# Attention projection of a three-layer block: per tile in the loop, or in batches behind it

## The diff under test

The projection of layer c (`c1`, `c2`) leaves the loop body. The loop keeps, for each tile, the mean and the two scale factors of the normalisation (`kept`). From the last body on, tiles are normalised again from `x_all` (`c_z`), transposed, scaled, split into high and low parts (`zt`, `c_low`), and multiplied for four tiles (512 columns) and then three tiles (384 columns) at once, in three fp32r products with split weights; the last tile is made by itself (`c2_last`) with sums of two halves. The trip of queries, keys and values through memory is gone: heads are written from PSUM to their places (`cq` on ScalarE, `ckv` and `last_heads` on VectorE). In the loop, the output projection of layer b (`b6`) of tile `i - 1` moves into body `i`, the value projection is cut in two around `a4`, `a1` and `a2` of tile `i + 2` move into body `i`, and the other engines' orders follow. The first expert's weights are loaded when the heads of all tiles are multiplied, not in the loop's last tiles.

```diff
             def a5(n):
                 wait(pe, "a_t4e", n + 1)
-                wait(pe, "c_qe", n - 1)
...
-            def b2v(n):
+            def b2v_begin(n):
                 wait(pe, "b_x2", n)
-                qkv(2).then_inc(s["b_v"], 1)
+                qkv(2, range(3))
+
+            def b2v_end(n):
+                qkv(2, range(3, DK)).then_inc(s["b_v"], 1)
...
+            def c2(batch, o):
+
+                n = 6 * batch + o
...
+                dst = (psA0, psA1)[n % 2][:, 0:(4 - batch) * P]
+                c = slice(o * P, (o + 1) * P)
+                for k in range(DK):
+                    nc.tensor.matmul(dst, WfqHi[:, k, c], z4hi[batch][:, k, :], start=(k == 0), stop=False)
+                    nc.tensor.matmul(dst, WfqHi[:, k, c], z4lo[batch][:, k, :], start=False, stop=False)
+                    last = nc.tensor.matmul(dst, WfqLo[:, k, c], z4hi[batch][:, k, :], start=False, stop=(k == DK - 1))
+                last.then_inc(s["c_mm"], 1)
...
             def body(i, first=False, last=False):
-
                 b1(i)
...
                 else:
-                    a2(i + 1)
-                b2qk(i)
-                first or c1(i - 1)
-                a3(i + 1), b2v(i)
-                first or c2q(i - 1)
-                a4(i + 1), b3(i), a5(i + 1), b4(i), a6(i + 1)
-                first or c2kv(i - 1, psA0)
-                b5(i)
+                    b6(i - 1)
+                b2qk(i), a3(i + 1)
+                last or a1(i + 2)
+                b2v_begin(i), a4(i + 1), b2v_end(i), a5(i + 1), b3(i), a6(i + 1)
+                if last:
+                    c1(0)
+                else:
+                    a2(i + 2, range(1))
+                b4(i)
...
-                a7(i + 1)
+                if last:
+                    c1(1)
+                a7(i + 1), b5(i)
+                last or a2(i + 2, range(1, DK))
...
-                b6(i)
-                last or a1(i + 2)
...
-            b1(n), b2qk(n), c1(n - 1), b2v(n), c2q(n - 1), b3(n), c2kv(n - 1, psA0), b4(n), b5(n), b6(n), c1(n)
...
+            c1(2), b6(n - 1), b1(n), c1(3)
+            b2qk(n), b2v_begin(n), b2v_end(n)
+            c2(0, 0), c1(4), c2(0, 1), b3(n), c2(0, 2), c1(5), b4(n), c2(0, 3), b5(n), c1(6), c2(0, 4), b6(n)
+            c2(0, 5), c2(1, 0), c1(7), c2(1, 1), c2(1, 2), c2(1, 3), c2(1, 4), c2(1, 5)
...
+            c2_last(psB2, (4, 5)).then_inc(s["c_last"], 1)
+            c2_last(psB0, (0, 1))
+            c2_last(psB1, (2, 3)).then_inc(s["c_last"], 1)
```

On VectorE the body and the tail become:

```diff
                 b_low(i)
-                first or c_norm(i - 1)
+                first or (b_out(i - 1), c_norm(i - 1))
                 last or a_norm(i + 2)
...
-                b_rope(i), a_score(i + 1), b_feat(i), a_rsum(i + 1)
+                first or c_keep(i - 1)
+                b_turn(i), a_score(i + 1), b_rope(i), a_rsum(i + 1), b_feat(i)
                 last or a_rowc(i + 2)
-                first or c_query(i - 1)
-                b_state(i), b_div(i), a_low(i + 1), b_lin_low(i)
+                if last:
+                    c_z(0), c_z(1), weights_c(0, 3)
+                b_state(i), a_low(i + 1)
...
-                a_out(i + 1), b_norm(i + 1), b_out(i)
+                b_div(i)
+                if last:
+                    c_low(0)
+                a_out(i + 1), b_norm(i + 1, lin=i)
...
+            c_z(2), c_low(1), b_low(n), c_z(3), b_out(n - 1), c_norm(n - 1), c_low(2), weights_c(3, 6), c_keep(n - 1), c_z(4)
+            c_low(3), b_turn(n), b_rope(n), c_z(5), b_feat(n), c_low(4), b_state(n), c_z(6), b_div(n)
+            c_low(5), b_lin_low(n), c_low(6)
+            dve.wait_ge(s["a_o"], NT)
+            ckv(0, 0), b_out(n), c_norm(n), c_keep(n), c_z(n)
+            ckv(0, 1), c_low(n)
...
+            ckv(1, 0), ckv(1, 1), last_heads()
```

More of the change, by code:

```diff
@@ L109, in build @@
         WfqT = wloop[:, 0:3072].rearrange("p (k n) -> p k n", k=DK)
+        WfqHi = over("WfqHi", "stream", 0, [DK, D + 2 * P])
+        WfqLo = over("WfqLo", "wloop", 0, [DK, D + 2 * P])
         Wout = wloop[:, 3072:5120].rearrange("p (k n) -> p k n", k=DK)
@@ L154, in build @@
         Wk = qbuf[:, 2048:4096].rearrange("p (k n) -> p k n", k=DK)
-        q_tile = [qbuf[:, n * D:(n + 1) * D] for n in (NT - 2, NT - 1)]
-        qT = qbuf[:, 0:4096].rearrange("p (c b) -> p b c", b=B)
+        qT = qbuf[:, 0:4096].rearrange("p (b c) -> p b c", b=B)
         WvHi = over("WvHi", "qbuf", 0, [DK, D])
@@ L180, in build @@
         sb("opThi_place", [P, D])
-        z2, _, z4, qfT, kv_stage, z4T = (stageB[:, i, :] for i in range(6))
+        z2, _, _, qfT, zeros, _ = (stageB[:, i, :] for i in range(6))
+        linThi, linTlo = over("linThi", "stageB", D, [D]), over("linTlo", "stageB", 5 * D, [D])
+        z4 = [stageB[:, 2, :], stage[:, 0, :]]
+        z4T = [stageB[:, 4, :], stage[:, 1, :]]
+        z4hi = [over("z4hi0", "stream", 4096, [DK, 4 * P]), over("z4hi1", "scratch", 0, [DK, 3 * P])]
+        z4lo = [over("z4lo0", "stream", 6144, [DK, 4 * P]), over("z4lo1", "stage", 2 * D, [DK, 3 * P])]
+        z4both = over("z4both", "stage", 5 * D, [DK, 2 * P])
         opThi = over("opThi", "opThi_place", 0, [D])
@@ L188, in build @@
         bvb = sb("bvb", [P, D])
-        zeros = kv_stage
-        kv_tile = [kv_stage[:, 2 * i * NB * B:2 * (i + 1) * NB * B].rearrange("p (w s b) -> p w s b", w=2, b=B) for i in range(2)]
+        kv_last = products[:, 0:2 * P].rearrange("p (w t) -> p w t", w=2)
         cst = sb("cst", [P, C_END])
@@ L296, in spread, with steps, heads_t, z4_part @@
             return t.unsqueeze(2).broadcast_to([P, CP * KVH, S])
[L298 to L304, removed]
+        def steps(batch):
+            return slice((0, 8, 14)[batch], (8, 14, 16)[batch])
+        def heads_t(src, n):
+            return src.rearrange("p (s b) -> p b s", b=B).unsqueeze(2).broadcast_to([P, B, KVH, n])
+        def z4_part(hi, lo, t):
+            if t < 7:
+                at = slice((t % 4) * P, (t % 4) * P + P)
+                return (hi, lo)[0][t // 4][:, :, at], (hi, lo)[1][t // 4][:, :, at]
+            return z4both[:, :, 0:P], z4both[:, :, P:2 * P]
         @block_.sync
@@ L343, in _ @@
-            sp.dma_start(acc[ROWS:ROWS + P, :], zeros).then_inc(s["kv_moved"], 16)
-            sp.dma_start(acc[ROWS + P:ROWS + CAP, :], zeros[0:REM, :]).then_inc(s["kv_moved"], 16)
-            sp.dma_start(WrT[:, :, :], wrouter).then_inc(s["q_moved"], 16)
+                         zeros[:, 0:DW - D].unsqueeze(1).broadcast_to([P, SLOTS // P, DW - D])).then_inc(s["zeroed"], 16)
+            sp.dma_start(acc[ROWS:ROWS + P, :], zeros).then_inc(s["zeroed"], 16)
+            sp.dma_start(acc[ROWS + P:ROWS + CAP, :], zeros[0:REM, :]).then_inc(s["zeroed"], 16)
@@ L346, in _ @@
+            sp.dma_start(WrT[:, :, :], wrouter).then_inc(s["wr_in"], 16)
             load_tile(2)
[L348 to L353, removed]
@@ L355, in _ @@
             with sp.Fori(3, NT) as m:
                 load_tile(m)
[L357 to L371, removed]
             sp.wait_ge(s["b_v"], NT)
             sp.dma_start(WprojT, wproj).then_inc(s["wlate_in"], 16)
-            sp.wait_ge(s["d_keys"], 1)
+            sp.wait_ge(s["c_last"], 2)
+            sp.dma_start(W1[0], w1[0].rearrange("p (k f) -> p k f", k=DK)).then_inc(s["w1_in0"], 16)
@@ L464, in u_row, with a2 @@
                 last.then_inc(s["p_vec"], 1)
-            def a2(n):
+            def a2(n, parts=range(DK)):
                 wait(pe, "a_t1e", n + 1)
-                for et in range(DK):
+                for et in parts:
                     for k in range(DK):
@@ L472, in a2 @@
                                                 z1T[:, k * P:(k + 1) * P], start=(k == 0), stop=(k == DK - 1))
-                last.then_inc(s["a_q"], 1)
+                if DK - 1 in parts:
+                    last.then_inc(s["a_q"], 1)
             def a3(n):
@@ L521, in b1, with qkv @@
                 transposes(psTb, z2).then_inc(s["b_t1"], 1)
-            def qkv(w):
+            def qkv(w, pieces=range(DK)):
                 c = slice(w * D, (w + 1) * D)
-                for k in range(DK):
+                for k in pieces:
                     hi, lo = opThi[:, k * P:(k + 1) * P], opTlo[:, k * P:(k + 1) * P]
@@ L574, in b6 @@
                 last.then_inc(s["b_w"], 1)
[L577 to L582, removed]
-                    for k in range(DK):
-                        last = nc.tensor.matmul(dst[:, j * P:(j + 1) * P], WfqT[:, k, o * P:(o + 1) * P],
-                                                z4T[:, k * P:(k + 1) * P], start=(k == 0), stop=(k == DK - 1))
-                last.then_inc(s[event], 1)
@@ L588, in c2q, with c1 @@
[L588 to L594, removed]
+            def c1(t):
+                wait(pe, "c_z", t + 1)
+                if t == 0:
+                    wait(pe, "a_t6e", NT - 1)
+                wait(pe, "c_t1e", t)
+                transposes(psTa, z4[t % 2]).then_inc(s["c_t1"], 1)
+            def c2(batch, o):
+                n = 6 * batch + o
```

(168 more changed lines are left out.)

27 lines of the change are left out of this document (9 added, 18 removed).

## The computation

```python
x = x + xattn(layernorm(x), ctx, ctx, side, ...)       # "a" in the kernel
x = x + linear_attn(layernorm(x), W_qkv, W_out)        # "b"
x = x + ffn(layernorm(x), ...)                         # "c", "d", "e" and the experts
...
def ffn(hidden, ...):                                   # S=16, B=64, H=512
    ln1 = layernorm(hidden, ln1_weight, ln1_bias)
    qkv = einsum('sbh,oh->sbo', ln1, qkv_weight)        # 16 query heads, 4 key and 4 value heads of 32
    q, k, v = ...                                       # k, v repeated for 4 query heads each
    scores = einsum('qbhd,kbhd->bhqk', q, k) / sqrt(32) # causal, then softmax over 16 positions
    attn_out = einsum('bhqk,kbhd->qbhd', softmax(scores), v)
    hidden = hidden + attn_out @ proj_weight.T
    ...                                                 # router, 2 of 16 experts, gather and sum
```

## Baseline

| what | value |
|---|---|
| measured time, median of 3 runs | 741.51 us (737.25 to 741.55) |
| the profiled execution's own time | 746.49 us |
| its span | 744.6 us |
| PE, DVE, ACT, POOL busy | 683.1, 431.2, 294.8, 110.8 us |
| mean granted TensorE clock | 0.956 |
| first matmul of the scores (L655) | 356.0 us |

### One profiled run, no edit

How to read it: one execution, slowest core, us unless ns; L and a number is a source line. 1 busy time by engine, 2 the same in 40 slices (tenths; PEclk the granted TensorE clock), 3 DMA queues, 4 the chain that set the end, 5 groups by cost and what they waited for, 6 DMA issues and landing times.

```text
span 744.6 us, 11875 instructions
## 1 busy us (share of the span) xinstructions
PE 683.1 (92%) x4303; PEld 540.6 (73%) x4303; DVE 431.2 (58%) x1023; ACT 294.8 (40%) x687; POOL 110.8 (15%) x114
## 2 busy tenths in 40 slices
PE   6978899999999999866967939899999999999998
PEld 3736577777777686755856839688878888888885
DVE  0057664545555544444566764587776766677773
ACT  0252422223232222182372323366555555666650
POOL 0021010101101010000202327031111112211110
PEclk9999999999999999996989958999999999999999
DMA  8969924343333330713000085798888888888835
GB/s 300 418 244 379 313 86 176 113 148 127 134 127 134 127 135 15 247 56 114 1 1 1 13 342 197 217 323 290 285 278 296 300 283 267 280 297 301 284 66 184
DMA packets 37128, 147.01 MB, mean 197 GB/s; under 512 B 9972, under 2 KB 14196, under 8 KB 30316
## 3 DMA queue, kind: packets, MB, share of 16 engines
q1 hardware_dynamic: 32940, 137.69, 51.0%
q0 software_dynamic: 4160, 8.94, 5.2%
HBM read 125.52 MB, written 21.31 MB: 197 GB/s over the span
## 4 chain that ended last, share of the span: by engine, by line
PE 55%; issue 29%; DVE 7%; ACT 4%; POOL 3%; DMA 1%; DVEq 0%; POOLq 0%; SPq 0%
PE bank L756 19%; PE bank L775 4%; PE bank L765 4%; PE bank L777 4%; PE bank L776 4%; PE bank L430 2%; PE bank L439 2%; PE bank L584 2%; ACT stream L945 2%; PE bank L816 2%; PE bank L713 1%; PE bank L655 1%; POOL x_all L1071 1%; POOL rstd L1053 1%; DVE stats L1136 1%
## 5 line engine op out<-in xcount | busy, mean ns | idle before, releaser
L756 PE MATMUL bank<-scratch,stream 128*128 128x160 f32 x1024 | 145.0, 303 | 3.9 <-DVE scratch L1480 2.3
L756 PEld LDWEIGHTS bank<-scratch,stream 128*128 128x128 f32 x1024 | 142.6, 192 | 6.6 <-DVE scratch L1480 2.6
L1510 DVE TENSOR_TENSOR w2lo<-stream,w2hi 128x512 fp32r<-128x512 f32 x128 | 87.7, 685 | 38.8 <-ACT w2hi L1010 38.6
L1010 ACT ACTIVATE w2hi<-stream 128x512 fp32r<-128x512 f32 x128 | 77.1, 614 | 0.0
L839 ACT ACTIVATE stageB<-bank,vec 128x128 f32<-128x128 f32 x64 | 24.1, 456 | 75.3 <-PE bank L430 75.3
L1053 POOL TENSOR_TENSOR rstd<-ve,mhalf 128x1 f32<-128x1 f32 x24 | 13.2, 551 | 270.4 <-DVE ve L1142 270.4
L775 PE MATMUL bank<-w2hi,h1hi 128*128 128x512 f32 x128 | 52.0, 406 | 0.4 <-ACT scratch L1016 0.4
L1119 POOL DMA_INDIRECT acc<-late,tokens x15 | 20.4, 1362 | 202.5 <-DVE late L1498 202.5
L777 PE MATMUL bank<-w2hi,h1lo 128*128 128x512 f32 x128 | 50.1, 391 | 0.0
L776 PE MATMUL bank<-w2lo,h1hi 128*128 128x512 f32 x128 | 49.8, 389 | 0.0
L1512 DVE TENSOR_TENSOR h1lo<-scratch,h1hi 128x128 fp32r<-128x128 f32 x128 | 37.4, 292 | 20.9 <-ACT h1hi L1018 20.4
(11 more groups left out here) (214 smaller groups left out, 1197.2 us busy)
## 6 DMA issues: line engine op xcount, KB each, us to landing
stream<-w SPq DMA_DIRECT2D x32, 2048.0 KB, 8.2
stream<-ctx_tr SPq DMA_DIRECT2D x8, 2048.0 KB, 7.8
stream<-ctx_nat SPq DMA_DIRECT2D x8, 2048.0 KB, 8.0
dispatched<-stageB SPq DMA_DIRECT2D x1, 5120.0 KB, 28.8
late<-dispatched SPq DMA_DIRECT2D x15, 256.0 KB
stream<-wqkv SPq DMA_DIRECT2D x1, 3072.0 KB, 24.2
stage<-phi SPq DMA_DIRECT2D x8, 256.0 KB, 7.3
acc<-x_all SPq DMA_DIRECT2D x1, 2048.0 KB, 14.9
```

Of the source, the lines that this page charges most:

```text
L756: last = nc.tensor.matmul(bank[2 + f % 2][:, 0:CAP], W1[q][:, k, f * P:(f + 1) * P], bufT[q][:, k, :], start=(k == 0), stop=(k == DK - 1))
L1010: nc.scalar.activation(w2hi[:, f, :], W2[q][:, f, :], ACT.Copy).then_inc(s["m_w2hi"], 1)
L1510: v.tensor_tensor(w2lo[:, f, :], W2[q][:, f, :], w2hi[:, f, :].bitcast(F32), ALU.subtract).then_inc(s["m_w2lo"], 1)
```

## Timing with the edit

Run time went down by 1.2%.

The changed kernel takes 732.3 us (median of 4 runs, 730.53 to 735.63), the kernel before 741.53 us (737.25 to 741.96): a ratio of 0.9882, 95% interval 0.9836 to 0.9928, so 9.2 us faster. Timed again beside each other, the two took 731.22 and 742.82 us, ratio 0.9847 (0.9782 to 0.9912). The traced executions are 735.63 us after (span 733.5) and 746.49 us before; a second trace of the kernel before has the same span as the first, 744.6 us, and lies above that kernel's median too.

The account below looks back on a forecast made before the run. The prediction took TensorE's matmul queue to set the pace in the row tile loop. Its terms, -26 for the loop, +9 for the longer end and -2 for the clock, summed to -19 us, for 722 us; range 708 to 736 us.

Parts of the forecast that it names:

- The loop: Row tile loop: TensorE sets the pace; bodies 1 to 6 lose 35 us, 9 taken back, gaining some 26 us.
- The tail: Last value projection's end to first scores: 54 us matmuls, 4 copy waits, 3 vector work; 61 us, 9 more.
- The clock: In the stretch from last value projection to first scores: fuller work keeps the clock up, worth about 2 us.
- The strongest way to the other side: Loop bodies wait on VectorE's chain, period near 36 us, longer end paid fully: about 752 us; slower by over 1%: 0.07.

## Looking back

### Why the prediction had the direction right and the gain twice too large

The kernel became 9.2 us faster (741.53 to 732.3 us); 19 us had been forecast, for 722 us. The main cause of the outcome: the loop became 28.3 us shorter, because the projection no longer stands in TensorE's queue there, and the tail behind the loop became 16.9 us longer, because the projection was put beside a chain of the last tile that itself starts later and still has to be waited for.

- **The loop: right.** Forecast: matmul work sets the pace, six bodies lose 5.8 us each and give back 1.5 to waits, 26 us in all. Measured: 242.65 to 214.34 us, and 31.3 us a body where it was 35.94 (the forecast's 36.2 set a start in the timeline against a start in the chain). That removed work does this, and not the new order, is shown in the main by the old kernel with three quarters of its loop projection left out: its body fell to 32.97 us with the old order, 2.97 us for 4.02 us of matmuls. About 1 us a body does not come back in either order, and only half of it or so stands as idle time of TensorE. The busy share of TensorE hardly tells the three apart (39.87, 39.13 and 39.32 of 40 us, before, after and in the cut kernel); its weight loads do (31.20, 25.41 and 27.05 us). The Trainium skill, in "Perfetto Trace Analysis", section "Identifying the Most-Contended Engine", says the same: matmul busy time is a poor measure of TensorE's headroom, since matmuls are pipelined, and the busy share of weight loads a better one. These windows agree.
- **The tail: the step that failed.** The prediction added up the matmul work from the end of the last value projection to the scores (54 us), put 4 us of waits for copies and 3 us of vector work on top, and came to 61 us, 9 more than before. Measured: 68.78 us, 16.9 more, and alike in a second trace (68.71 us). TensorE was busy for 58.2 us of it, and the waits took 8.1 us in place of 4 (3.26, 1.72 and 0.95 us for VectorE, 2.18 for ScalarE), with 2.47 us of vector work at the end. The batches were to fill idle time, but TensorE's idle time went only from 14.55 us (37.29 of 51.84 us busy before) to 10.6. A sum of matmuls was also the wrong model for most of the stretch: with the two batches cut to a quarter, 21.9 us of matmuls by the forecast's prices, the tail fell by only 7.6 us, to 61.22, while the idle time rose from 10.6 to 17.95 us and the clock fell from 0.98 to 0.86. So only about a third of the batches' time showed; the rest came back as waits and as matmuls that took longer.
- **What the forecast left out of the tail** is the order of TensorE's queue. Before, the last tile's query matmuls started 5.49 us after the last value projection; in the changed kernel 11.88 us after, 6.4 us later. Transposes of a tile for the batch stand ahead of the last tile's own work, wait 3.26 us for VectorE and hold up what is behind them, and the next ones wait 2.18 us for ScalarE. With the last tile's transposes moved ahead of them, and nothing else changed, the query matmuls came 7.53 us after, the tail fell to 64.43 us and the kernel to 728.18 us. That is 4.35 us of the tail's 16.9. Of the rest, if the parts add up (no run made both changes), 7.6 us is the batch work that showed when three quarters of the batches were cut. Most of it lies at the end, where TensorE has no gap and 8.5 us of matmuls of the second batch stand between the last tile's finished operands and its own projection. About 2 us is the remainder of the later start, and some 3 us lies between the last tile's queries and the scores and was not taken apart. VectorE has 41.5 us of work in the tail, where it had 23.3; what that costs by itself no run shows.
- **The clock: it rose, but what that is worth no run shows.** Forecast: a fuller tail keeps the clock up, 2 us. It did go from 0.84 to 0.98 there, inside the tail's longer time. The time behind the tail fell by 4.4 us, and that this lies near the 2 us is luck, since it was mostly something that the prediction passed over: the queries are now stored with each batch entry's columns side by side. From the first scores to the first weighted sum it takes 12.37 us where it took 17.32; with the old layout put back it takes 17.34, at a clock of 0.90 before, 0.86 after and 0.90 with the old layout back. The weight load of a score matmul takes 138 ns (median), and 251 ns with a stride. The Trainium skill, in "Advanced Engine Details and Errata", section "Memory Cachelines", has 16-byte lines in SBUF and a penalty when each access falls in another line; the two layouts agree with it.
- **The experts: not foreseen.** They take 286.09 us, 3.2 us more, and 286.04 in a second trace, where two traces of the kernel before have 282.87. Nearly all of it is the second expert, 21.29 us from its first matmul to the third expert's, where it was 18.61: TensorE waits 1.70 us for ScalarE there, at a clock of 0.69 for 11 us (0.84 before). ScalarE's first output of the first expert starts 22.9 us after the first expert's first matmul (before: 21.2), behind tables that come from the dispatched rows. The dispatch itself starts 9.9 us ahead of the first expert's first matmul, where it started 14.0 us ahead. That the experts now run into the dispatch is a reading of the trace; no run tried it, and what holds the dispatch back is open.
- **The strongest way to the other side**, a loop that VectorE's chain keeps at 36 us a body (about 752 us), did not come: a body takes 31.3 us. In the tail that chain does set part of the time: 5.9 of the 8.1 us of waits are for VectorE.

By stretches the forecast was -26, +9 and -2, in all -19; the traces have -28.3, +16.9, and -4.9, -2.7 and +3.2 behind the tail, in all -15.8. The tail alone is 7.8 us longer than the 61 us forecast for it. The first trace of the changed kernel adds 4.6 us of a low clock at its start, which is not the change's (66.10 us to the first query matmul, 62.41 in the second trace, 60.8 to 61.9 in three kernels with the same beginning). The rest of the distance to the medians' 9.2 us lies in the executions: those of the kernel before go from 737 to 747 us, and the two traced ones, 744.6 us long, are of the upper half. The second traces, 744.6 and 729.9 us, are 14.7 us apart.

### What to carry to other kernels

Work that leaves a loop with a full engine is gained for the most part (three quarters to four fifths of it here), but where it is put again it has to be counted against the chain that is already there: ask of that stretch what it takes with the moved work away, and not only what all its matmuls add up to. In an in-order queue, work added beside a critical chain belongs behind the chain's next step, not ahead of it, since one wait at the head stops everything behind it. A change that moves data also changes how the next stage reads it; look at the layout of every buffer that the diff touches.

### What the runs showed of the hardware

- A weight load of 64 columns of 128 rows in float32 took 138 ns (median) from columns side by side and 251 ns with a stride of 64 elements, and the last 64 score matmuls went from 4.91 us in the kernel before to 2.08.
- In the changed kernel's tail TensorE stood 3.26 us without a matmul. The next ones of 512 columns came 0.43 us apart at a granted clock of 0.50 (285.7 to 287.6 us), and 0.23 us apart at 1.00 from 288.0 us on. With the two batches cut to a quarter, the mean clock of the tail was 0.86 where it was 0.98.
- The first query matmul, with the same instructions ahead of it, came at 60.8 to 66.1 us in five executions. In the latest the clock was 0.76 and 0.73 from 20 to 40 us, in another (62.4 us) 0.92 and 0.91.
